# A convolution block in the frequency domain on one core: the last image goes through a tail of its own

## The edit

Only the last image is handled otherwise; the loops stay as they are.

- Terms: `terms_last` (DVE) writes them to tiles of their own, `t_last` (the memory of `z32`, which is no longer used then), and no longer waits for `products(30)`; eight columns of them are zeroed before.
- Products: the first half of `prod` is made by DVE, ahead of `spatial(31)`, the second by POOL in `product_last`, which stands inside `unfold(29)`, between its two `waves` and its addition to x. Both wait for the terms and for `reduce(30)`.
- Inverse: ACT lays out the inverse transform over all 256 pixels (`inverse_all`, three copies, ahead of `y_copy(30)`), the second half of the odd part with its sign turned. PE adds its two matmuls of 256 columns onto the product of `qt` in bank 6, so `folded_copy(31)`, the `waves` of image 31 and their addition fall away.
- Input: ACT multiplies x of image 31 by the gate's factor and adds the shift beforehand, between `folded_copy(30)` and `y_copy(31)`. DVE ends with one addition of bank 6 to x.
- Store: SP stores the last image outside its loop, on a semaphore of its own.

```diff
@@ -268,6 +268,8 @@
         y_sb = sb("y_sb", [P, 2, C])
         folded = sb("folded", [P, 2, P])
         waves = sb("waves", [P, 2, P])
+        inverse_all = sb("inverse_all", [P, 2, HW])
+        t_last = z32[:, :, :].rearrange("p k s -> p (k s)").rearrange("p (c m a s) -> p c m a s", c=2, m=2, a=2)
 
         bank = [ps(f"bank{n}", [P, 512])[:, :] for n in range(8)]
         mixed_slot = bank[4].rearrange("p (m a s) -> p m a s", m=2, a=2)
@@ -302,6 +304,7 @@
             "dft_done", "xt_done", "w_done", "spec_ready", "sw_ready"))
         terms_ready, prod_ready, qt_ready, y_done, y_ready = (sem(n) for n in (
             "terms_ready", "prod_ready", "qt_ready", "y_done", "y_ready"))
+        inverse_ready, x_scaled, last_ready = sem("inverse_ready"), sem("x_scaled"), sem("last_ready")
         sp_done, sp_added, folded_done, folded_ready, waves_ready, fin_ready, stored = (sem(n) for n in (
             "sp_done", "sp_added", "folded_done", "folded_ready", "waves_ready", "fin_ready", "stored"))
 
@@ -347,9 +350,11 @@
             sp.dma_start(rwf_t[:, :, :], branch_r.rearrange("i (f m) -> i f m", f=NF)).then_inc(in_branch, 16)
             sp.dma_start(sp_t[:, :, :, :], branch_s.rearrange("i (q f m) -> i q f m", q=PAIRS, f=NF)).then_inc(in_branch, 16)
             out_v = out.rearrange("b c h w -> c b (h w)")
-            with sp.Fori(0, NB) as i:
+            with sp.Fori(0, NB - 1) as i:
                 sp.wait_ge(fin_ready, i + 1)
                 sp.dma_start(one(out_v, i), one(x_all, i)).then_inc(stored, 16)
+            sp.wait_ge(last_ready, 1)
+            sp.dma_start(out_v[:, NB - 1], x_all[:, NB - 1]).then_inc(stored, 16)
             sp.wait_ge(stored, 16 * NB)
 
         @block.gpsimd
@@ -411,7 +416,16 @@
                 pool.tensor_tensor(prod[:, :, :, 0, :], halved[0][:, :, 0], halved[1][:, :, 1], ALU.subtract).then_inc(prod_ready, 1)
                 pool.tensor_tensor(prod[:, :, :, 1, :], halved[0][:, :, 1], halved[1][:, :, 0], ALU.add).then_inc(prod_ready, 1)
 
-            def unfold(i, ahead=True):
+            def product_last():
+                i = NB - 1
+                pool.wait_ge(terms_ready, 3 * i + 3)
+                pool.wait_ge(y_done, i)
+                pool.wait_ge(prod_ready, 2 * i)
+                halved = [t_last[:, n].rearrange("p m a (o s) -> p m a o s", o=2) for n in range(2)]
+                pool.tensor_tensor(prod[:, :, :, 1, :], halved[0][:, :, 1], halved[1][:, :, 0], ALU.add).then_inc(prod_ready, 1)
+            def unfold(i, ahead=True, between=None):
 
                 pool.wait_ge(folded_ready, 2 * i + 2)
                 if ahead:
@@ -420,6 +434,8 @@
                     pool.wait_ge(fin_ready, i)
                 pool.tensor_tensor(waves[:, 0, :], folded[:, 0, :], folded[:, 1, :], ALU.add).then_inc(waves_ready, 1)
                 pool.tensor_tensor(waves[:, 1, :], folded[:, 0, :], folded[:, 1, :], ALU.subtract).then_inc(waves_ready, 1)
+                if between:
+                    between()
                 pool.wait_ge(waves_ready, 2 * i + 2)
                 pool.wait_ge(sp_added, i + 1)
                 pool.tensor_tensor(one(x_all, i), one(x_all, i), waves[:, :, :].rearrange("p u s -> p (u s)"), ALU.add).then_inc(fin_ready, 1)
@@ -431,9 +447,9 @@
                 for i in (2 * j, 2 * j + 1):
                     products(i)
                     unfold(i - 1)
-            for i in (NB - 2, NB - 1):
-                products(i)
-                unfold(i - 1, False)
+            products(NB - 2)
+            unfold(NB - 3, False, product_last)
+            unfold(NB - 2, False)
 
         @block.scalar
         def _(act):
@@ -658,10 +674,14 @@
                 round_of(2 * pair + 1, pair, 1)
             spectrum(NB - 1)
             spatial_mix(NB - 1)
+            act.activation(inverse_all[:, :, 0:P], inverse[:, :, :], ACT.Identity).then_inc(inverse_ready, 1)
+            act.activation(inverse_all[:, 0, P:], inverse[:, 0, :], ACT.Identity).then_inc(inverse_ready, 1)
+            act.activation(inverse_all[:, 1, P:], inverse[:, 1, :], ACT.Identity, scale=-1.0).then_inc(inverse_ready, 1)
             y_copy(NB - 2)
             folded_copy(NB - 2)
+            act.activation(x_all[:, NB - 1, :], x_all[:, NB - 1, :], ACT.Identity,
+                           bias=coef[:, 1, NB - 1:NB], scale=coef[:, 0, NB - 1:NB]).then_inc(x_scaled, 1)
             y_copy(NB - 1)
-            folded_copy(NB - 1)
 
         @block.vector
         def _(dve):
@@ -1038,17 +1058,29 @@
             with dve.Fori(LOOP, NB // 2 - 1) as j:
                 round_of(2 * j, 0)
                 round_of(2 * j + 1, 1)
-            terms(NB - 1)
+            def terms_last():
+                i = NB - 1
+                dve.wait_ge(spec_ready, i + 1)
+                dve.wait_ge(w_done, i + 1)
+                re_last, im_last = t_last[:, 0], t_last[:, 1]
+                wide_shape = [P, 2, 2, P - 2]
+                tt(re_last[:, :, :, 2:P], spec[:, :, :, 2:P], mixed_slot[:, :, 0, 2:P].unsqueeze(2).broadcast_to(wide_shape), ALU.mult).then_inc(terms_ready, 1)
+                tt(im_last[:, :, :, 2:P], spec[:, :, :, 2:P], mixed_slot[:, :, 1, 2:P].unsqueeze(2).broadcast_to(wide_shape), ALU.mult).then_inc(terms_ready, 1)
+                tt(re_last[:, :, :, 0:2], spec[:, :, :, 0:2], mixed_slot[:, :, :, 0:2], ALU.mult).then_inc(terms_ready, 1)
+            steps.did(dve.memset(t_last[:, 1, :, :, 0:2], 0.0))
+            terms_last()
+            steps.settle()
+            dve.wait_ge(terms_ready, 3 * NB)
+            dve.wait_ge(y_done, NB - 1)
+            halved = [t_last[:, n].rearrange("p m a (o s) -> p m a o s", o=2) for n in range(2)]
+            tt(prod[:, :, :, 0, :], halved[0][:, :, 0], halved[1][:, :, 1], ALU.subtract).then_inc(prod_ready, 1)
             spatial(NB - 1)
             finish(NB - 2)
-            finish(NB - 1)
-
-            dve.wait_ge(folded_ready, 2 * NB)
-            dve.wait_ge(fin_ready, NB - 1)
-            steps.did(tt(waves[:, 0, :], folded[:, 0, :], folded[:, 1, :], ALU.add))
-            steps.then(tt(waves[:, 1, :], folded[:, 0, :], folded[:, 1, :], ALU.subtract))
-            dve.wait_ge(sp_added, NB)
-            tt(x_all[:, NB - 1, :], x_all[:, NB - 1, :], waves[:, :, :].rearrange("p u s -> p (u s)"), ALU.add).then_inc(fin_ready, 1)
+            dve.wait_ge(sp_done, NB)
+            dve.wait_ge(x_scaled, 1)
+            tt(x_all[:, NB - 1, :], x_all[:, NB - 1, :], bank[6][:, 0:HW], ALU.add).then_inc(last_ready, 1)
 
         @block.tensor
         def _(pe):
@@ -1370,7 +1402,15 @@
             reduce(NB - 2)
             compose(NB - 2, NB // 2)
             reduce(NB - 1)
-            compose(NB - 1, NB // 2)
+            pe.wait_ge(qt_ready, NB)
+            pe.wait_ge(sp_added, NB - 1)
+            for m in range(2):
+                mm(bank[6][:, 0:HW], pw2_t[:, m, :], qt[:, m, :], start=(m == 0), stop=False)
+            pe.wait_ge(y_ready, NB)
+            pe.wait_ge(inverse_ready, 3)
+            for odd in range(2):
+                last = mm(bank[6][:, 0:HW], y_sb[:, odd, :], inverse_all[:, odd, :], start=False, stop=(odd == 1))
+            last.then_inc(sp_done, 1)
 
 
 def packed(pack, rows, parts):
```

## The computation

```python
xp = jnp.einsum('bhwc,mc->bhwm', xc, w_pw1)               # 128 -> 256 channels
xp = star_scale * jnp.square(jax.nn.relu(xp)) + star_bias
xf = jnp.fft.rfft2(xp, axes=(1, 2), norm='ortho')
weight = jnp.einsum('bfc,hwf->bhwc', routeing.astype(cw.dtype), cw)
spatial_weight = jnp.einsum('bfc,hwf->bhwc', spatial_routeing, spatial_weights)
xs = jnp.fft.irfft2(xf * weight, s=(H, W), axes=(1, 2), norm='ortho')
out = xp * spatial_weight + xs
out = jnp.einsum('bhwm,dm->bhwd', out, w_pw2)             # 256 -> 128 channels
x = x + out
```

## Where the time went without the edit

| what | value |
|---|---|
| median of 3 runs | 268.70 us (268.66, 268.70, 271.92) |
| the profiled execution | 268.3 us, of which the span from the first to the last instruction is 266.5 us |
| PE busy over the span | 92% |
| DVE, ACT, POOL busy | 73%, 60%, 41% |
| mean granted clock of TensorE | 0.997 |

### Its profile

The page is one execution under the profiler, slowest core; times in us unless marked ns, Lnnn a source line. Parts: engine busy times, 40 slices in busy tenths (PEclk is TensorE's granted clock), DMA queues, the critical chain, the costliest instruction groups (busy, mean ns, idle before and its releaser), DMA issues.

```text
span 266.5 us, 6842 instructions
## 1 busy us (share of the span) xinstructions
PE 245.8 (92%) x2185; PEld 189.2 (71%) x2185; DVE 195.1 (73%) x542; ACT 160.6 (60%) x376; POOL 110.1 (41%) x198
## 2 busy tenths in 40 slices
PE   0678799999999998999999999999999999999993
PEld 0678665454544455786888888998888888888873
DVE  3998999935919534798498997876768768678672
ACT  2024586456764746664658768667576675775741
POOL 2423332200000001345357467565675656747682
PEclk9999999999999999999999999999999999999998
DMA  7999100000000000000001001001010010000101
GB/s 215 356 320 364 52 2 2 1 4 0 2 2 0 0 2 0 1 25 22 20 20 41 20 22 42 20 22 39 22 39 20 20 39 20 28 31 20 39 23 58
DMA packets 9482, 13.18 MB, mean 49 GB/s; under 512 B 732, under 2 KB 8924, under 8 KB 9332
## 3 DMA queue, kind: packets, MB, share of 16 engines
q1 hardware_dynamic: 9428, 12.80, 14.8%
q10 hardware_dynamic: 32, 0.08, 0.2%
HBM read 8.69 MB, written 4.19 MB: 48 GB/s over the span
## 4 chain that ended last, share of the span: by engine, by line
PE 66%; DVE 13%; issue 9%; POOL 5%; ACT 3%; DMA 3%; SPq 0%; POOLq 0%; ACTq 0%; DVEq 0%
PE bank L1149 19%; PE bank L1287 9%; PE bank L1297 7%; PE bank L1243 7%; PE bank L1230 5%; PE bank L1304 4%; PE bank L1059 4%; DMA x_all<-in_x 3%; PE bank L1262 2%; PE bank L1159 2%; POOL prod L412 2%; PE bank L1203 2%; PE bank L1089 1%; DVE qt L983 1%; DVE stats L701 1%
## 5 line engine op out<-in xcount | busy, mean ns | idle before, releaser
L411 POOL TENSOR_TENSOR prod<-t_re,t_im 128x256 f32<-128x256 f32 x32 | 23.3, 730 | 58.0 <-DVE t_re L976 57.1
L957 DVE TENSOR_SCALAR xp<-sq_v,later_sb 128x512 f32<-128x512 f32 x32 | 17.6, 550 | 34.5 <-ACT sq_v L573 34.3
L1149 PE MATMUL bank<-z_all,split_h 128*64 128x450 f16 (+2 forms) x320 | 37.4, 374 | 1.3 <-ACT z_all L489 1.3
L1287 PE MATMUL bank<-later_sb,prod 128*128 128x128 f32 x256 | 36.5, 286 | 1.2 <-POOL prod L412 1.1
L421 POOL TENSOR_TENSOR waves<-folded 128x128 f32<-128x128 f32 x31 | 14.1, 456 | 51.3 <-DVE eo L964 51.2
L1287 PEld LDWEIGHTS bank<-later_sb,prod 128*128 128x128 f32 x256 | 31.1, 192 | 5.3 <-POOL prod L412 3.8
L1243 PE MATMUL bank<-later_sb,eo 128*128 128x128 f32 x256 | 34.0, 276 | 0.0
L1297 PE MATMUL bank<-qt,later_sb 128*128 128x256 f32 x128 | 32.9, 380 | 0.0
L603 ACT ACTIVATE folded<-bank,coef 128x128 f32<-128x128 f32 x32 | 11.8, 367 | 34.5 <-PE bank L1304 28.1
L1243 PEld LDWEIGHTS bank<-later_sb,eo 128*128 128x128 f32 x256 | 31.1, 192 | 1.0 <-issue 0.4
L1149 PEld LDWEIGHTS bank<-z_all,split_h 128*64 128x64 f16 x320 | 17.2, 110 | 18.3 <-issue 4.6
(11 more groups left out here) (159 smaller groups left out, 490.5 us busy)
## 6 DMA issues: line engine op xcount, KB each, us to landing
x_all<-in_x SPq DMA_DIRECT2D x8, 512.0 KB, 9.0
out<-x_all SPq DMA_DIRECT2D x32, 128.0 KB, 1.7
sp_t<-in_branch_s SPq DMA_DIRECT2D x1, 2560.0 KB, 15.5
later_sb<-in_later SPq DMA_DIRECT2D x1, 918.5 KB, 9.2
sym_all<-in_sym SPq DMA_DIRECT2D x1, 292.5 KB
early_sb<-in_early SPq DMA_DIRECT2D x1, 278.0 KB, 3.7
rwf_t<-in_branch_r SPq DMA_DIRECT2D x1, 256.0 KB, 12.2
kan_sb<-in_kan ACTq DMA_DIRECT2D x1, 80.8 KB, 3.2
```

Of the source, the lines that this page charges most:

```text
L411: pool.tensor_tensor(prod[:, :, :, 0, :], halved[0][:, :, 0], halved[1][:, :, 1], ALU.subtract).then_inc(prod_ready, 1)
L1149: last = mm(dst[:, :, rows_out, cols_out], w[:, t, :], pixels(z_all[:, b:b + 2, part, :])[:, :, rows_in, cols_in], start=(n == 0 and t in ...
L1287: last = mm(bank[1][:, odd * C:(odd + 1) * C], prod[:, m, odd].rearrange("p a s -> p (a s)"), pw2_t[:, m, :], start=(m == 0), stop=(m == 1))
```

## Expected

PE sets the loop's pace, but the last image's path counts: products and terms 0.61, minus full-width inverse 0.41, plus 1.02 behind PE, plus SP 0.06, gains 1.28 us; 268.70 becomes 267.4, range 266.7 to 268.6.

## Timing with the edit

Faster: a run takes 0.54% less time than it did.

The changed kernel takes 267.57 us (median of 22 executions, 266.67 to 270.95) against 268.8 (median of 22, 268.16 to 272.48). The medians differ by 1.23 us. The ratio is 0.9946 with a 95% interval from 0.9931 to 0.9962: 1.45 us less (1.0 to 1.85), clear of noise, and no difference by the bound of 2%. Forecast were 267.4 us and a gain of 1.28.

What follows compares the result with a forecast made beforehand.

Steps and rivals of the forecast that it cites:

- Terms: Image 31's terms on DVE, in tiles of their own: begin near 256.87, 0.4 us earlier, and end near 258.2.
- is kept: Of the 0.4 us by which the terms start earlier, 0.26 remains, since the products must wait for reduce(30).
- Products: Image 31's halves on DVE and POOL, released by reduce(30) at 258.34: POOL ends near 259.53, the pair costing 1.15 us.
- the turns: DVE's two-SBUF-input product and POOL's product exclude each other; POOL waits till about 258.8, ending 259.53 rather than 259.31.
- PE: reduce(31) queues behind image 30's inverse, free at 259.50, and begins at 259.57, 0.61 us earlier; full inverse 0.87, not 0.46.
- The narrow margins: y_copy(31) and the read of bank 6 by finish(30) come just in time: zero delay taken, 0.2 us left in the range.
- The end: Behind the last matmul, one addition from PSUM, 0.04 and 0.47 us, ending 262.98, replaces 1.53 us.
- the best end: Largest gain of the sum, 1.4 us: no turns, and the last addition at L1051's 0.42.
- SP's part: The last store, outside SP's loop, needs no register step between wait and store: 0.06 us gained.
- ACT: Three layouts ahead of y_copy(30) and the scaled x ahead of y_copy(31): zero delay; rival of ACT late, gain 0.7 to 0.8.
- the one with GpSimd first in the turns: DVE's half kept out until about 259.1, qt product 0.2 late: gain 1.1, 267.6 us; chance 0.28 together with ACT late.
- a store waits for a code block: Rival: code fetched under the last store costs it up to 2.1 us, giving 269.5 us; chance 0.04.

Runs made afterwards that it cites:

- the PSUM input: Changed kernel with DVE's half of image 31's product reading its second input from PSUM bank 5, for timing only: tail 6.60 us, as in the changed kernel.
- DVE alone: Changed kernel with both halves of image 31's product made on DVE, none on POOL: tail 6.62 us against 6.60, ratio to the kernel before 1.0007.
- Three edits: On the changed kernel: image 30's products shared, both image 31 products on DVE, bank 0 for bank 6: tails 6.49, 6.62, 6.49 us; together 6.10.
- the old tiles: Changed kernel with image 31's terms written to the old tiles, waiting for POOL's products of image 30: tail 6.66 us against 6.60, ratio to before 0.9917.
- image 30 shared: Changed kernel with image 30's products also split between POOL and DVE: tail 6.49 us against 6.60, ratio to the kernel before 0.9955.

## Review

### Why the prediction was right

The sum was 1.28 us, and 1.32 were measured from `mix(31)` to the end of the span; the tail was forecast at 262.98 - 256.39 = 6.59 us and is 6.60. The path was right, step for step; that the tail agrees to 0.01 is luck, since misses of about 0.1 stand against each other. Times are again behind `mix(31)`:

- Terms: forecast to begin 0.48 behind `mix(31)` and to end at 1.8; they began at 0.50 and ended at 1.83. The zeroing took 0.07 beside POOL's product and delayed nothing. That 0.26 of it "is kept" is near to what the start of the products shows before and after (2.33 and 2.09), but does not hold for the end: with the products shared, the own tiles give 0.17 at `reduce(31)` and 0.06 at the end.
- Products: the turns were read from the one row of L865, and POOL's end was forecast at 3.14; it was 3.10. Two misses offset each other here. The sum had DVE start 0.04 behind `reduce(30)` and POOL 0.24 behind; both are shown 0.14 behind it, at 259.10. And the pair was priced at 1.15, as 0.42 and 0.73 one after the other, but took 1.01: POOL's wait, inside its 1.01, is 0.28 and not the whole 0.42 of DVE's operation.
- PE: `reduce(31)` was forecast at 3.18, 0.04 behind POOL's end and 0.07 behind PE's own inverse of image 30, and came at 3.15, 0.05 behind POOL's end. That PE's queue takes most of what faster products could give is what the PSUM input shows: the products end 0.28 earlier, `reduce(31)` starts 0.06 earlier. With DVE alone they end only 0.09 earlier and it starts 0.04 earlier.
- The narrow margins: `y_copy(31)` was in time (the full inverse took its place in the chain with 0.88), the bank was not: the `qt` product came 0.11 late, within the 0.2 that the range held for it. The prediction had that happen if a step slipped, and none did: `finish(30)` ended at 4.03 as forecast, with the weights due at 4.07 by the sum; what the sum put at nothing is the way from its end to the load of the weights, 0.12 here (261.04 to 261.16) and 0.11 to 0.12 in the five other profiles in which this wait is the last.
- The end: the last addition took 0.42, the price of the best end, and not L987's 0.47, and began 0.02 and not 0.04 behind PE. These 0.07 and the 0.03 at `reduce(31)` made up for the 0.11 of the bank. SP's part was about 0.1 and not 0.06; besides the register step a MOVE of 0.03 went. This is what lifts 1.28 to 1.32.
- ACT: the three layouts ended 0.26 before `y_copy(30)` was due, and the scaled x ended at 261.33 for a `y_copy(31)` at 261.35. Both were forecast at zero.
- Of the rivals, the one with GpSimd first in the turns did not happen in the changed kernel, and did when the products of image 30 were shared; the last store landed in 1.7, and from 262 us on no packet of the instruction queue was moved. That a store waits for a code block was not tried.

The split of the sum was a little off: 0.67 was forecast for terms, products and SP and 0.61 for the inverse. Alone they measure 0.52 in the tail (0.63 at `reduce(31)`, less the 0.11 of bank 6) with SP's 0.1 behind it, and 0.71, of which 0.67 are the inverse itself.

### What to carry to other kernels

A tail is summed on one engine's queue: write down where each step starts behind a fixed event, and each earlier step is worth only what the next queue or buffer leaves of it. Three edits that were worth 0.11, -0.02 and 0.11 us alone gave 0.50 together, since each alone ran into a bound that another one lifted. An event that must cross from one engine to another is a term of that sum too: here it was 0.12 us from the end of an operation on DVE to PE's load of weights. Before work is shared between VectorE and GpSimd, look in the trace for an operation of the same kind that ran beside the other engine: its length tells whether the two run at once or in turns.

### What was not expected of the hardware

The turns themselves were forecast. New is how they go. In these traces a DVE operation with two SBUF inputs took its turn with POOL's products and additions, whichever came first, once by 0.01 us: POOL 1.01 for 0.73 when DVE was in front, DVE 0.99 for 0.42 when POOL was, DVE 0.58 behind the rest of an addition. With one input from PSUM both ran at once at 0.73 and 0.42.

The second operation doesn't wait for the whole of the first. Take from its recorded length the time that it takes alone, and the rest is its wait; by this estimate the wait ended 0.13 to 0.14 before the end of the other operation in each of the five pairs shown (L865, the changed kernel, the old tiles, both on DVE, image 30 shared). So two products in turns took 1.0 us and not 1.15.

The wait is inside the recorded length and not in the idle time before it, so it is to be looked for as an operation that is too long. Which of the two comes first could not be told beforehand: with both released by the last operation of the terms, DVE was 0.05 ahead with the old tiles and POOL 0.01 ahead with the products of image 30 shared.
